# Softmax attention in a pipeline of batches: output part, row turns, keys and queries at later steps of the order of work

### What does this kernel compute?

```python
x = _rmsnorm(xn, g1)                       # 8 x 512 x 256
q = (x @ wq)  # 16 heads of 16
k, v = x @ wk, x @ wv                      # 4 heads of 16, each used by 4 query heads
q = q * cos + _rotate_half(q) * sin
k = k * cos + _rotate_half(k) * sin
scores = einsum('bhqd,bhkd->bhqk', q, k) / sqrt(16)
scores = where(causal, scores, -inf)
out = softmax(scores) @ v
out = out.reshape(B, S, D) @ wo
```

### What does the change do?

The eight pieces of the tail stand at steps 9 to 21 instead of 6 to 16, in stages that also have a max part; in the last stages they stay. The pieces of the front begin one step later, and its last three turns (transposes of keys and queries) three steps later. For a stage with exp, the front's pieces n = 0 to 8 were at steps 10, 13, 16, ..., 34 and the step behind each; they are now at 11, 14, ..., 26 and then 31, 34, 37. The pieces of pv and ot fill steps that the front leaves free.

```diff
-        TAIL_AT = [6, 7, 9, 10, 12, 13, 15, 16]
+        TAIL_AT, LAST_TAIL_AT = [9, 10, 12, 13, 16, 17, 20, 21], [6, 7, 9, 10, 12, 13, 15, 16]
...
-            front_at = [rows_at[1] + 2 + 3 * n + k for n in range(NF) for k in range(2)]
+            front_at = [rows_at[1] + 3 + 3 * n + 2 * (n >= KT + NJ) + k for n in range(NF) for k in range(2)]
...
-                if t is not None and i in TAIL_AT:
-                    out.append(("tail", *divmod(TAIL_AT.index(i), 2)))
+                tail_at = TAIL_AT if m is not None else LAST_TAIL_AT
+                if t is not None and i in tail_at:
+                    out.append(("tail", *divmod(tail_at.index(i), 2)))
```

### Where does the old version spend its time?

One profiled execution on the slowest core, in us unless ns is written; L12 is line 12 of the kernel. 1 busy time (PEld: TensorE's weight loads), 2 busy tenths in 40 slices (PEclk: granted clock), 3 DMA queues, 4 the chain that ended last, 5 costly groups with the idle time before them and its releaser, 6 DMA issues. The chain is left out here.

```text
span 1610.8 us, 27693 instructions
## 1 busy us (share of the span) xinstructions
PE 1484.0 (92%) x10088; PEld 1188.9 (74%) x10088; DVE 883.7 (55%) x2204; ACT 620.4 (39%) x1272; POOL 421.2 (26%) x331
## 2 busy tenths in 40 slices
PE   3899999999997799999999999966999999999997
PEld 2666676666655678787886888856888888888886
DVE  5878778778741656646546456484333333333332
ACT  4044554554554333424324232220333334333333
POOL 3011011001000324335334252211333333333332
PEclk8689999999998799999999999978999999999999
DMA  4625534632601543434334322133922222222222
GB/s 120 123 51 101 99 60 82 121 76 38 114 2 30 173 140 116 125 99 151 109 108 125 111 90 59 15 130 113 300 39 36 41 35 39 41 34 41 37 38 27
DMA packets 95986, 136.27 MB, mean 85 GB/s; under 512 B 12160, under 2 KB 62848, under 8 KB 95856
## 3 DMA queue, kind: packets, MB, share of 16 engines
q1 hardware_dynamic: 76464, 104.34, 25.0%
q0 software_dynamic: 19392, 30.16, 10.2%
HBM read 78.72 MB, written 55.18 MB: 83 GB/s over the span
## 5 line engine op out<-in xcount | busy, mean ns | idle before, releaser
L1945 PE MATMUL ps<-W,xT 128*128 x1206 | 318.3, 399 | 1.1 <-DMA W<-w_scratch 1.1
L508 ACT ACTIVATE prob<-ps 128x512 f32<-128x512 f32 x320 | 188.2, 600 | 176.9 <-PE ps L432 173.3
L1945 PEld LDWEIGHTS ps<-W,xT 128*128 128x128 f32 x1206 | 213.4, 189 | 36.8 <-issue 1.5
L2041 DVE TENSOR_TENSOR h<-sl,ps 128x256 f32<-128x256 f32 x201 | 84.7, 421 | 276.3 <-ACT sl L2011 276.3
L1920 POOL DMA_INDIRECT out<-yo,qs x67 | 106.3, 1587 | 299.5 <-ACT yo L2023 289.5
L400 PE MATMUL ps<-kp,qs 128*128 128x512 f32 (+3 forms) x512 | 176.8, 402 | 6.2 <-DVE maxs L598 6.2
L2011 ACT ACTIVATE sl<-ps 128x256 f32<-128x256 f32 x201 | 77.0, 383 | 242.3 <-PE ps L1945 242.3
L598 DVE CUSTOM_DVE_ANT_0 ps<-ps,causal 128x512 f32<-128x512 f32 (+1 forms) x256 | 156.0, 640 | 24.1 <-PE ps L400 23.2
L400 PEld LDWEIGHTS ps<-kp,qs 128*128 128x128 f32 x512 | 96.3, 208 | 62.8 <-DVE maxs L598 24.7
L426 PE MATMUL ps<-qs,kp 128*128 128x512 f32 (+3 forms) x512 | 137.6, 334 | 1.4 <-DMA qs<-negT 1.4
L105 PE MATMUL ps<-W,hT 128*128 x402 | 129.7, 323 | 0.0
(11 more groups left out here) (252 smaller groups left out, 3260.7 us busy)
## 6 DMA issues: line engine op xcount, KB each, us to landing
W<-w_scratch SPq DMA_DIRECT2D x72, 256.0 KB, 6.0
qs<-qk_scratch SPq DMA_DIRECT2D x96, 128.0 KB
rt<-in_L_ffn_w SPq DMA_DIRECT2D x24, 384.0 KB, 3.8
w_scratch<-whi SPq DMA_DIRECT2D x24, 384.0 KB, 4.3
w_scratch<-wlo SPq DMA_DIRECT2D x24, 384.0 KB, 2.8
qk_scratch<-qk SPq DMA_DIRECT2D x16, 512.0 KB, 5.7
kp<-qk_scratch SPq DMA_DIRECT2D x96, 64.0 KB
x_sb<-in_L_attn_x POOLq DMA_DIRECT2D x8, 512.0 KB, 4.6
```

The source lines that it names most:

```text
L508: nc.scalar.activation(o, w, ACT.Exp, scale=HD ** -0.5).then_inc(exp_done, 1)
L1945: last = nc.tensor.matmul(ps[:, HB + s % 3, :], l, r, start=(n == 0), stop=(n == 5))
L2041: nc.vector.tensor_tensor(h32[s % 2], sl[s % 2], ps[:, HB + s % 3, 256:512], ALU.mult).then_inc(h_ready, 1)
```

### How long did it take before?

| | before |
|---|---|
| median of 3 | 1603.94 us |
| profiled execution, its time | 1612.61 us |
| its span | 1610.8 us |
| granted TensorE clock, mean | 0.958 |
| PE busy | 1484.0 us (92%) |
| DVE busy | 883.7 us (55%) |
| ACT busy | 620.4 us (39%) |
| POOL busy | 421.2 us (26%) |

### Faster or slower?

New time over old: 1.0085, so slower.

The kernel takes 1619.43 us after the change (median of six, 1613.96 to 1622.1) against 1605.23 us for the kernel before in the same session: the ratio is 1.0085, with a 95% interval of 1.0068 to 1.0102. It became slower by about 14 us, where 1599 us was forecast. The profiled execution after took 1619.65 us, with a span of 1617.8 us and a mean granted clock of 0.961.

The account below looks back on a forecast made before the run. VectorE was taken as the limit in a stage's first 13 us, TensorE being busy nearly throughout. Savings of about 7 us, less about 2 us at six boundaries, led to 1599 us, range 1591 to 1607.

Parts of the forecast that it names:

- the loads come later by 3.2 us: At stage boundaries: the second transposed part is evacuated 3.2 us later, and the next batch's first-half loads wait for its store.
- a slack of 1.6 us: At the boundary: loads seem to end at about 246 us, TensorE's first score product is ready at 247.6.
- a late boundary costs only 0.2 to 0.5 us: At six boundaries: VectorE reaches the first score result only at 249.24, hiding most delay; about 2 us lost in all.
- the sum: Over the stages: savings of 6 x 0.7 + 5 x 0.6, about 7 us, against about 2 us for six boundaries.
- the output part's move saves 0.7 us a stage: In the crowded stage start: the later tail takes out one 0.68 us VectorE subtraction, about 0.7 us in each of six stages.
- the rotated rows 0.6: In the front: rotated rows get two more steps, so TensorE's wait of about 0.6 us goes, counted five times.
- waits for the maxima: At the stage start: most of the tail's removed TensorE waits turn into these, since VectorE stays full.
- strongest way to the other side: At every boundary: loads end later or slip over 3.2 us, TensorE stalls about 2.5 us beyond the slack; about 1612 us.
- Slower by over 0.2%: Whole kernel: the outcome of a time more than 0.2% longer, chance 0.18.

### Why was the prediction wrong?

The main cause, outright: the last three turns of keys and queries stand three steps later, so the loads of the next stage's keys and queries land after TensorE is ready for them. TensorE waits 1.5 to 2.2 us at each of six boundaries, 11.3 us in all, and at four of the six its clock falls from 2.4 to 1.2 GHz for a while. With these turns moved alone, and nothing else, the kernel took 1619.36 us against 1605.93 (waits of 1.3 to 2.0 us, a fall at four of six); with the full change it took 1619.43 against 1605.23. With the turns one step late in place of three, and all else as in the full change, the wait shrank to 0.2 us at one boundary and the kernel took 1610.47 us.

**That the loads come later by 3.2 us: right, with 2.95 us.** From the first of these loads to the next boundary, taken at the issue of the load of the row maxima `negT`, there were 13.0 us before (235.53 to 248.56) and 10.1 us after (183.48 to 193.56), so 2.95 us less. The issues of that queue before and after the change, with start and us:

```profile
235.53 2.20 SPq L347 DMA_DIRECT2D qs<-qk_scratch  x3
...
248.56 1.40 SPq L329 DMA_DIRECT2D qs<-negT  x2
```

```profile
177.45 3.64 SPq L320 DMA_DIRECT2D qk_scratch<-qk  x2
...
183.48 2.28 SPq L348 DMA_DIRECT2D qs<-qk_scratch  x3
...
188.61 1.36 SPq L351 DMA_DIRECT2D kp<-qk_scratch  x3
190.01 0.42 SPq L320 DMA_DIRECT2D qk_scratch<-qk  x1
190.48 0.47 SPq L325 DMA_DIRECT2D y_scratch<-y  x1
193.56 1.40 SPq L330 DMA_DIRECT2D qs<-negT  x2
```

**That they ended at about 246 us before, and TensorE was ready at 247.6, a slack of 1.6 us: too large.** After the change TensorE goes on 11.4 us behind the first load (194.88 less 183.48), and 10.7 to 11.4 us at the six boundaries. The 11.4 us set on 235.53 give 246.9 us, an estimate, where TensorE was ready at 247.57: a slack of 0.6 us, and of 1.3 us with 10.7. With the turns one step late the first load stood 11.8 to 11.9 us ahead of the boundary in place of 13.0, and TensorE waited at one of six boundaries, 0.2 us, which also puts the slack at about 1 us. At the boundary of these rows, 2.95 less 0.6 is 2.3 us, and by so much TensorE's first score product comes later: 1.32 us behind the issue for `negT` (194.88 against 193.56), where it stood 0.99 us ahead of it (247.57 against 248.56). The 2.07 us recorded as its wait begin only at the end of the product before, at 192.81.

**That a late boundary costs only 0.2 to 0.5 us, about 2 us for all six, since VectorE isn't ready sooner: this is the step that failed.** The six cost 12.5 us in the trace of the full change. Where the clock stayed up, and but for the last boundary, the size was about right: with the turns moved alone, two stages with a wait of 1.3 and 1.5 us took 0.1 and 0.2 us more than before, as the wait took the place of two others of 0.6 and 0.5 us; with the full change, one with a wait of 1.5 us took 0.5 us more. The step left out that TensorE's clock can fall at such a wait. In the stages where it fell, the cost was 1.6 to 3.7 us each with the turns alone, and 1.7 to 3.5 us with the full change. With the turns alone these four stages hold 9.4 us of a growth of 9.3 us in the seven stages compared (the rest cancels); with the full change they hold 10.0 of 11.7 us. At one boundary eight value products took 1.94 us in place of 1.06, and VectorE, which was to hide the delay, waited for its first scores, 1.40, 1.10 and 1.29 us one behind the other.

What the fall of the clock takes, counted as the clock's shortfall in windows of 1 us, is 1.7 us each time and 3.4 us once, 8.5 us in the full change; an estimate, and a little high, as TensorE was also idle meanwhile. With ten unread products of TensorE put in the wait, so that the loads ended no sooner but the engine was busy, the ratio to the kernel before came down from 1.0085 to 1.0033: about 8 of the 14 us (4 to 12 by the intervals), which fits. The same fall costs little where the loads are in time: a shortfall of 1.7 us made a stage 0.5 us longer with the output part moved alone, and 0.2 us longer than its neighbours with the turns one step late. So it is the late boundary and the fall together that cost; why the fall is hidden in the one case and not in the other wasn't tried by itself.

The Trainium skill, in "TensorE: Matmul & The Clock Gate", section "HAM oscillation — how this bites in real kernels", describes such a pattern: in a matmul kernel whose products wait about 3 to 5 us for each transfer, the array goes into its slow state and the next group of products starts slow. The trace agrees in that the granted clock stands at 0.50 behind the wait; here the waits are shorter, 1.5 to 2.2 us, and at three of the four boundaries the clock fell only behind the end of the wait.

**The last boundary** costs 2.1 us at full clock in the trace of after (50.59 against 48.49 us). That stage has no statistics and no rows for VectorE, so little is there to hide the wait; the sum had given it the same 0.2 to 0.5 us as the others. With the turns alone the clock fell there too, and the stage cost 3.7 us.

**That the output part's move saves 0.7 us a stage and the rotated rows 0.6, about 7 us together: this did not come either.** Two of the waits named did go (4.5 us to 0.8, and 3.4 us to none; the third went from 6.9 to 5.6). But with the output part moved alone a stage at full clock took 56.20 us against 56.37, a saving of 0.17 us, and the kernel became slower by 5 us, 1610.22 us against 1604.78. About half of the waits turned into waits for the maxima, where most had been said: with the output part moved alone, between 60 and 480 us, TensorE's waits at the output's first transposes went from 9.2 to 1.0 us, and its waits for the maxima from 7.3 to 11.4 us. What the rotated rows' wait was worth wasn't measured by itself. What had not been said is that the first steps of a stage are now without the output part's products, and that the clock fell there in two of six stages, after two waits of under 0.5 us. That this is what makes the median 5 us slower isn't shown: the traced execution was the shortest of the six, and a stage in which the clock fell cost 0.5 us there.

**The prediction's strongest way to the other side**, loads later than the slack, with a stall of 2.5 us at every boundary and 1612 us, named the right place. The stalls came out at 1.5 to 2.2 us, and the time 7 us higher than it gave: it had no fall of the clock in it, and it kept the 7 us of savings that did not come. Slower by over 0.2% had been given a chance of 0.18.

**Open:** the turns alone and the full change cost the same, though the output part's move alone costs 5 us; the parts don't add up. One reason is on record: with the whole front later and the output part back in its place, the kernel took 1619.81 us, the clock fell in three of the six stages, and the three at full clock took 1.2 to 1.4 us more than before, with two new waits of the output projection of 0.6 us each. These two waits are absent with the full change, so the output part's move may save beside the later front what it costs alone; that isn't shown. With the turns one step late, 0.4 us a stage at full clock remain unexplained.

### What carries over to other kernels?

Before moving a producer later in a software pipeline, follow its data through the store and the loads to the first reader in the next stage, and subtract the delay from the slack there: here a wait list without any wait for these loads hid a slack of only about 1 us. Price a new idle spell of TensorE twice, with its clock up and with a fall behind it: a wait of 1.3 to 1.5 us cost 0.1 to 0.5 us where the clock stayed up, and waits of 1.3 to 2.2 us cost 1.6 to 3.7 us where it fell. The Trainium skill, "DMA: Bandwidth & Descriptors", section "Rules for kernel authors", says to issue a DMA early and to wait on it late; the runs agree, as placing the last turns two steps of 48 sooner or later made the difference between 1610.5 and 1619.4 us.

### What did the runs show of the hardware?

The clock does not fall at every wait of the same length: with the turns moved alone, it fell at waits of 1.27, 1.61, 1.92 and 2.02 us and stayed up at 1.33 and 1.45 us; after the full change it fell at 1.60, 1.87, 2.07 and 2.17 us and stayed up at 1.50 and 2.06 us. It also fell without a long wait, in the run with the output part moved alone, after waits of 0.47 and 0.45 us. The traces of the kernel after and of the six experiments show 19 stages in which it fell among the six of each that begin with a boundary of the kind above: by windows of 1 us, the clock's shortfall is 1.7 us in 16 of them and 3.4 us in three. The time of one and the same kernel can go with it: the run with value products put ahead of the boundary took 1601.3 to 1603.2 us in the three executions with a mean granted clock of 0.966 to 0.970, and 1607.6 to 1610.2 us in the seven at 0.958 to 0.962. It doesn't always: with ten unread products in the wait, executions at a mean clock of 0.964 and 0.967 took 1618.32 and 1614.31 us, and others at the same two values took 1611.47 and 1605.75 us.
